# DLRM tower: the slots of the last two units are moved to z's partitions by products with identity columns, and ScalarE takes half of the last layer's ReLU

## The chip, the cores and the metric

One core of a Trainium2 chip. The metric is device time in microseconds of one execution of the whole program. The kernel before took 170.29 us (median of 3 runs, 169.97 to 170.59). TensorE is called PE, VectorE DVE, ScalarE ACT, GpSimd POOL and SyncE SP, as in the profile.

## The reference

For 512 samples, one row of 256 numbers is looked up in each of 32 tables. Per sample, all 496 dot products of two different rows are formed and joined with 16 dense numbers. Three dense layers follow (512, 256 and 1 outputs), the first two with bias and ReLU. All is fp32.

```python
e = jnp.stack([tbl_0[ids[:, 0]], ..., tbl_31[ids[:, 31]]], axis=1)   # [512, 32, 256]
dots = jnp.einsum('bnd,bmd->bnm', e, e)
z = dots[:, iu, ju]                                                  # iu < ju, [512, 496]
h = jnp.concatenate([z, dense_ctx], axis=1)                          # [512, 512]
h = jnp.maximum(h @ W_top1 + b_top1, 0.0)
h = jnp.maximum(h @ W_top2 + b_top2, 0.0)
y = h @ W_top3                                                       # [512, 1]
```

## The kernel before

**Tiles.** A tile is four samples by 32 fields, 128 rows of 256 numbers, one on each partition. The 512 samples make 128 tiles, two tiles a pair, eight tiles a unit (16 units), 32 tiles a batch (4 batches of 128 samples). For batches 0 and 1 four small tables are held on chip and looked up by products with one-hot columns (lines 612 to 625). All other rows are gathered by POOL, one indirect DMA per 128 rows.

**Stages.** PE transposes each gathered tile (`transpose`, line 573), DVE and ACT copy the result from PSUM to `xt` in turns, and PE multiplies each tile with itself (`product`, line 594). The result holds, for each of the four samples on its 32 partitions, a 32 x 32 block of dot products. For the last unit only these blocks are computed: a product of 128 rows by 32 columns for each group of 32 output partitions. Otherwise DVE and ACT take the blocks out of the full square (`take_blocks`). As the block is symmetric, a lane keeps 16 slots of its 32 products; DVE merges the upper half into the lower one by a predicated copy (`take_upper`, and `take_last` for the last unit), which leaves `slots`: partitions (sample j, lane), and per tile 16 slots.

**Spreading.** The first layer wants 128 partitions of contraction: slot (m, q), m and q from 0 to 3, is to lie on the partitions 32 q to 32 q + 31 of `z[:, m]`. So each cell (j, q) is a copy of 32 partitions by 32 elements, from the partitions of j to those of q (`spread`, line 339), 16 cells a unit. DVE takes 9 and ACT 7 of them. For unit 14 ACT takes 5 and POOL 11, for unit 15 DVE 8, ACT 7 and POOL 1 (lines 149, 150, 384, 385, 529, 566, 567).

**Layers.** Per chunk of 128 outputs of layer 1 there is one product with the dense context (`context`, line 663) and four with z (`layer1`, line 683), all accumulated in PSUM; ACT applies bias and ReLU. Layer 2 has two chunks of outputs (`layer2`), whose bias and ReLU DVE applies (`relu2`, line 440); layer 3 has one row of outputs (`layer3`), copied out by `keep_y`. The layers of batches 0 to 2 are worked in between the products of later tiles, by a plan made ahead. Those of the last batch stand at the end: PE writes the four contexts, then 14 transposes of the identity whose result nobody reads (line 744, `WARM`), waits in `z_complete` for all of z, and goes on with the layers, chunk by chunk. An fp32 product is two instructions in the trace, a transpose one.

**Order.** Each engine runs its own list in order, and semaphores join them. The last Gram products (`last_gram`, line 656) wait for the copies of the last two tiles, which wait for their gathers. Each of DVE, ACT and POOL adds to a semaphore of its own (`z_dve`, `z_act`, `z_pool`) when its cells of a unit are copied.

Of the kernel before, what the change touches and what calls it, by code (L numbers as in the profile page):

```python
# [9 lines left out]
ACT = mybir.ActivationFunctionType  # L10

P = 128
B = 512
F = 32
# [4 lines left out]
KH1, KH2 = H1 // P, H2 // P  # L19
J = P // F  # L20
TILES = B // J
UNIT = 8
UNITS = TILES // UNIT
# [3 lines left out]
S = F // 2  # L27
Q = 4
MM = S // Q
N = 128  # L30
WARM = 14

# [8 lines left out]
LAST = BATCHES - 1  # L43
# [18 lines left out]
ORDER = [FIRST] + list(range(FIRST)) + list(range(FIRST + 1, UNITS))  # L62
# [8 lines left out]
PAIRS = len(PAIR)  # L71
# [70 lines left out]
LAST_UNIT = UNITS - 1  # L142
# [3 lines left out]
CELLS = [(j, q) for j in range(J) for q in range(Q)]  # L146
DVE_CELLS, ACT_CELLS = CELLS[:9], CELLS[9:]

BEFORE_LAST_CELLS = [CELLS[:5], CELLS[5:]]
LAST_CELLS = [CELLS[:8], CELLS[8:15], CELLS[15:]]  # L150

LANE = np.arange(F)[:, None]
SLOT = np.arange(S)[None, :]

# [8 lines left out]
def dlrm_tower(nc, table, ids, eye, takes_upper, ctx_t, w1z, w1c, b1, w2, b2, w3, y):  # L163
    with ExitStack() as stack:
# [6 lines left out]
        def sem(name):  # L171
            return stack.enter_context(nc.semaphore(name))
# [4 lines left out]
        identity = sbuf("identity", [P, P])  # L177
        b1_sb = sbuf("b1_sb", [P, KH1])
        b2_sb = sbuf("b2_sb", [P, KH2])
# [15 lines left out]
        slots = sbuf("slots", [P, 2, UNIT, F])  # L195
        z = sbuf("z", [P, MM, B])
# [6 lines left out]
        h2_sb = sbuf("h2_sb", [P, KH2, N])  # L203
# [5 lines left out]
        gram_ps = [psum(f"gram_ps{i}", [P, UNIT, J, F]) for i in range(2)]  # L209
        mlp_ps = psum("mlp_ps", [P, 4, N])  # L210
        hot_ps = psum("hot_ps", [P, KD, len(HOT) * N])
# [29 lines left out]
        slots_ready = sem("slots_ready")  # L241
        z_dve = sem("z_dve")
        z_act = sem("z_act")
        z_pool = sem("z_pool")
        h1_done = sem("h1_done")
        h1_ready = sem("h1_ready")
        h2_done = sem("h2_done")
# [35 lines left out]
        def h2_ps(batch, n):  # L283
            if batch == LAST and n == 1:
                return hot_ps[:, 0, 0:N]
            return mlp_ps[:, 2 + n, :]
# [50 lines left out]
            sp.wait_ge(y_stored, 16)  # L337

        def spread(engine, copy, cells, done, u):

            engine.wait_ge(slots_ready, u + 1 if u < LAST_UNIT else u + 2)
            b, v = divmod(ORDER[u], BT // UNIT)
            for j, q in cells:
                held = slots[F * j:F * j + F, u % 2, :, 0:S].rearrange("p g (m q) -> p m g q", q=Q)
                if b in HOT:

                    to = z[F * q:F * q + F, :, samples(b)].rearrange("p m (g j v) -> p m g j v", j=J, v=J)[:, :, :, j, v]
                else:
                    to = z[F * q:F * q + F].rearrange("p m (g j) -> p m g j", j=J)[
                        :, :, UNIT * ORDER[u]:UNIT * (ORDER[u] + 1), j]  # L350
                last = copy(to, held[:, :, :, q])  # L351
            last.then_inc(done, 1)

        @block.gpsimd
        def _(pool):
            nc.gpsimd.iota(row_in_chunk[:], [[P, MOST]], base=0, channel_multiplier=1).then_inc(rows_in_chunk, 1)

            def gather(n, numbers):
                nc.gpsimd.indirect_dma_start(  # L359
                    rows[:, n % RING, :], None, table, bass.IndirectOffsetOnAxis(ap=numbers, axis=0),  # L360
                ).then_inc(rows_landed[n % RING], 16)

            for p in range(PAIRS):
                if p == 0 or p == PLAIN[UNIT // 2]:

                    pool.wait_ge(numbered, 1 if p == 0 else 3)
                if p >= RING // 2:

                    pool.wait_ge(transposed, p - RING // 2 + 1)
                b = PAIR[p][0]  # L370
                if b in HOT and PAIR[p][1:] == (0, 0):
                    pool.wait_ge(hot_numbered, HOT.index(b) + 1)
                for n in range(2):
                    if b in HOT:
                        v, i = PAIR[p][1:]
                        gather(2 * p + n, hot_number[:, HOT.index(b), 2 * v + n, i:i + 1])
                    else:
                        t = BT * b + 2 * PAIR[p][1] + n
                        gather(2 * p + n, row_number[:, t:t + 1])

            pool.wait_ge(transposed, PAIRS + 1)
            spread(pool, nc.gpsimd.tensor_copy, BEFORE_LAST_CELLS[1], z_pool, LAST_UNIT - 1)
            spread(pool, nc.gpsimd.tensor_copy, LAST_CELLS[2], z_pool, LAST_UNIT)

        def copy_pair(engine, copy, p):
            engine.wait_ge(transposed, p + 1)
# [35 lines left out]
        def _(dve):  # L424
# [15 lines left out]
            def relu2(batch, n):  # L440
                dve.wait_ge(b2_loaded, 16)

                dve.wait_ge(h2_done, batch * KH2 + (n + 1 if batch == LAST else KH2))
                nc.vector.tensor_scalar(h2_sb[:, n, 0:N], h2_ps(batch, n), b2_sb[:, n:n + 1], 0.0,
                                        ALU.add, ALU.max).then_inc(h2_ready, 1)
# [80 lines left out]
            dve.wait_ge(z_act, LAST_UNIT - 1)  # L526
            take_last(0, FIRST_SIX, GRAM_PAIRS - 1)
            take_last(1, LAST_TWO, GRAM_PAIRS)
            spread(dve, nc.vector.tensor_copy, LAST_CELLS[0], z_dve, LAST_UNIT)
            for n in range(KH2):  # L530
                relu2(LAST, n)
            keep_y(LAST)

        @block.scalar
        def _(act):
            def relu1(batch, n):
                act.wait_ge(b1_loaded, 16)

                act.wait_ge(h1_done, batch * KH1 + (n + 1 if batch == LAST else KH1))
                nc.scalar.activation(h1_sb[:, n, 0:N], h1_ps(batch, n), ACT.Relu,  # L540
                                     bias=b1_sb[:, n:n + 1]).then_inc(h1_ready, 1)

            def copy_hot(f):

                act.wait_ge(hot_done, f + 1)
                nc.scalar.copy(hot_xt[:, :, :, :, :, HOT_FIELD + f].rearrange("p h j k s -> p (h j) k s"),  # L546
                               field_ps(f).rearrange("p k (g s) -> p g k s", s=F)).then_inc(hot_copied, 1)

            for p in range(LAST_PAIR):
                if p % 2 == 1:  # L550
                    copy_pair(act, nc.scalar.copy, p)
                for f in range(HF):
                    if p == HOT_ENDS[f] + 1:
                        copy_hot(f)
                for u in ENDED[p]:
                    take_blocks(act, nc.scalar.copy, (2, 3), u, ALL, UNIT // 2 * (u + 1), blocks_ready)

                for u in ENDED[p - 1] if p else []:
                    if u < LAST_UNIT - 1:
                        spread(act, nc.scalar.copy, ACT_CELLS, z_act, u)  # L560
                for batch in range(LAST):
                    if p == TURN[batch] + RELU1:
                        for n in range(KH1):
                            relu1(batch, n)
            copy_last(act, nc.scalar.copy, 0)
            spread(act, nc.scalar.copy, BEFORE_LAST_CELLS[0], z_act, LAST_UNIT - 1)
            spread(act, nc.scalar.copy, LAST_CELLS[1], z_act, LAST_UNIT)
            for n in range(KH1):
                relu1(LAST, n)

        @block.tensor
        def _(pe):
# [83 lines left out]
            def last_gram():  # L656
# [3 lines left out]
                pe.wait_ge(last_xt_ready[1], 1)  # L660
                product(TILES - 1).then_inc(gram_ready, 1)

            def context(batch, n):
                pe.wait_ge(ctx_loaded, 32)
                if n == 0:

                    if batch:
                        pe.wait_ge(y_ready, batch)
                    else:
                        pe.wait_ge(hot_copied, HF)  # L670
                nc.tensor.matmul(h1_ps(batch, n), w1c_sb[:, n * P:(n + 1) * P], ctx_sb[:, samples(batch)],  # L671
                                 start=True, stop=False)

            def z_complete(batch):
                pe.wait_ge(w1_loaded, 16)

                units = max(map(ORDER.index, range(BT // UNIT * batch, BT // UNIT * (batch + 1)))) + 1
                pe.wait_ge(z_dve, units - (batch == LAST))
                pe.wait_ge(z_act, units)
                if batch == LAST:  # L680
                    pe.wait_ge(z_pool, 2)

            def layer1(batch, n):
                for m in range(MM):
# [13 lines left out]
            def layer3(batch):  # L698
                pe.wait_ge(w3_loaded, 16)
                for k in range(KH2):  # L700

                    pe.wait_ge(h2_ready, batch * KH2 + (k + 1 if batch == LAST else KH2))
                    last = nc.tensor.matmul(y_ps(batch), w3_sb[:, k:k + 1], h2_sb[:, k, 0:N], start=(k == 0),  # L703
                                            stop=(k == KH2 - 1))
                last.then_inc(y_done, 1)
# [31 lines left out]
            pe.wait_ge(last_xt_ready[0], 1)  # L737
            pe.wait_ge(last_xt_ready[1], 1)
            pe.wait_ge(blocks_ready, 2 * LAST_UNIT)
            for n in range(KH1):  # L740
                context(LAST, n)

            for _ in range(WARM):
                nc.tensor.transpose(hot_ps[:, 1, 0:N], identity[:], identity[:])  # L744
            z_complete(LAST)
            layer1(LAST, 0)
            for k in range(KH1):
# [47 lines left out]
```

## Time and profile before

| | |
|---|---|
| median of 3 runs | 170.29 us (169.97 to 170.59) |
| the profiled execution | 171.33 us, of which the span from first to last instruction 169.4 |
| PE | busy 150.4 us, 89% of the span |
| POOL | 117.1 us, 69% |
| DVE | 96.2 us, 57% |
| ACT | 71.5 us, 42% |
| granted clock of PE, mean | 0.980 |

The span is that of one execution with the profiler on. A row of the timeline gives the start of a group of like instructions, the time from its first start to its last end, engine and line, the operation, what is written and read, and the count; in brackets stands how long the engine had been idle and what ended that. [...]

### The profile page before, as it was taken

How to read it: one execution, taken by the hardware profiler on the slowest of the kernel's cores; microseconds unless marked ns; L12 is line 12 of the kernel's file. 1: busy time of each engine (PE TensorE's matmuls, PEld its weight loads, DVE VectorE, ACT ScalarE, POOL GpSimd, SP SyncE). 2: the span in 40 equal slices, each digit the busy share in tenths (PEclk: the TensorE clock that was granted, in tenths of full speed). 3: DMA queues.
4: the chain of work that ended last, by engine and by line, in shares of the span. 5: the costliest groups of instructions: out<-in, count | busy, mean ns of one | idle time of the engine just before them, and what ended most of it. 6: DMA issues, size and time to landing. Idle time of an engine off the chain costs nothing.

```text
span 169.4 us, 3342 instructions
## 1 busy us (share of the span) xinstructions
PE 150.4 (89%) x1242; PEld 139.1 (82%) x1242; DVE 96.2 (57%) x277; ACT 71.5 (42%) x191; POOL 117.1 (69%) x137
## 2 busy tenths in 40 slices
PE   0494999999999899999996999999699996996994
PEld 0233998888888799998995999999599996984992
DVE  2999439457222249999466546671838455734502
ACT  3000125424231617777555455561817344525420
POOL 3777777777777777777777777777777777774400
PEclk9999699999999999999999999999999999999699
DMA  1387969597973433334334333343343333432000
GB/s 31 93 234 240 276 174 307 156 329 221 345 211 94 121 97 105 115 95 107 113 96 116 100 105 115 93 121 100 99 120 95 106 112 97 115 102 66 2 4 0
DMA packets 11745, 22.14 MB, mean 131 GB/s; under 512 B 2582, under 2 KB 7728, under 8 KB 11601
## 3 DMA queue, kind: packets, MB, share of 16 engines
q0 software_dynamic: 5760, 15.74, 31.9%
q1 hardware_dynamic: 5969, 6.19, 11.9%
q8 instruction: 10, 0.16, 0.4%
q14 instruction: 6, 0.05, 0.1%
HBM read 21.92 MB, written 0.00 MB: 129 GB/s over the span
## 4 chain that ended last, share of the span: by engine, by line
PE 82%; DMA 6%; ACT 3%; issue 3%; POOL 3%; DVE 1%; ACTq 0%; DVEq 0%
PE gram_ps L603 32%; PE xt_ps L576 13%; PE mlp_ps L621 9%; PE hot_ps L621 8%; PE mlp_ps L685 7%; DMA rows<-in_table,row_number 5%; PE mlp_ps L693 4%; POOL rows L359 3%; ACT h_sb L540 2%; PE mlp_ps L671 2%; PE mlp_ps L703 1%; PE hot_ps L744 1%; DMA ids_sb<-in_ids 1%; PE gram_ps L685 1%; ACT hot_xt L546 1%
## 5 line engine op out<-in xcount | busy, mean ns | idle before, releaser
L359 POOL DMA_INDIRECT rows<-in_table,row_number x64 | 60.9, 951 | 21.3 <-issue 18.3
L359 POOL DMA_INDIRECT rows<-in_table,hot_number x56 | 53.1, 949 | 17.1 <-issue 16.2
L576 PE MATMUL xt_ps<-identity,rows 128*128 128x128 f32 x238 | 37.8, 282 | 10.3 <-DMA rows<-in_table,row_number 9.0
L576 PEld LDWEIGHTS xt_ps<-identity,rows 128*128 128x128 f32 x238 | 29.0, 145 | 14.9 <-issue 7.9
L603 PE MATMUL gram_ps<-hot_xt 128*128 128x128 f32 x256 | 31.6, 275 | 0.5 <-ACT hot_xt L546 0.5
L351 DVE COPY z<-slots 32x32 f32<-32x32 f32 x134 | 30.0, 224 | 2.1
L603 PEld LDWEIGHTS gram_ps<-hot_xt 128*128 128x128 f32 x256 | 30.0, 192 | 0.7 <-issue 0.7
L603 PE MATMUL gram_ps<-xt 128*128 128x128 f32 x224 | 29.7, 283 | 0.0
L351 ACT COPY z<-slots 32x32 f32<-32x32 f32 x110 | 27.0, 246 | 5.1 <-DVE slots L428 2.5
L603 PEld LDWEIGHTS gram_ps<-xt 128*128 128x128 f32 x224 | 27.9, 199 | 0.0
L393 DVE COPY hot_xt<-xt_ps 128x512 f32<-128x512 f32 x14 | 14.7, 1048 | 22.6 <-PE xt_ps L576 22.4
L393 ACT COPY hot_xt<-xt_ps 128x512 f32<-128x512 f32 x14 | 14.7, 1050 | 26.8 <-PE xt_ps L576 26.7
L418 DVE COPY slots<-gram_ps 32x256 f32<-32x256 f32 x30 | 12.4, 415 | 18.9 <-PE gram_ps L603 18.6
L418 ACT COPY slots<-gram_ps 32x256 f32<-32x256 f32 x30 | 10.9, 364 | 25.2 <-PE gram_ps L603 25.0
L399 ACT COPY xt<-xt_ps 128x512 f32<-128x512 f32 x15 | 8.8, 589 | 28.7 <-PE xt_ps L576 28.6
L399 DVE COPY xt<-xt_ps 128x512 f32<-128x512 f32 x16 | 11.0, 684 | 12.6 <-PE xt_ps L576 12.5
L621 PE MATMUL mlp_ps<-one_hot,hot_table 128*128 128x256 f32 (+2 forms) x72 | 17.0, 379 | 0.0
L621 PE MATMUL hot_ps<-one_hot,hot_table 128*128 128x256 f32 (+1 forms) x64 | 15.3, 379 | 0.0
L621 PEld LDWEIGHTS mlp_ps<-one_hot,hot_table 128*128 128x128 f32 (+2 forms) x72 | 13.1, 190 | 1.5
L685 PE MATMUL mlp_ps<-z,w1z_sb 128*128 128x128 f32 x104 | 13.7, 275 | 0.0
L685 PEld LDWEIGHTS mlp_ps<-z,w1z_sb 128*128 128x128 f32 x104 | 12.7, 192 | 0.0
L621 PEld LDWEIGHTS hot_ps<-one_hot,hot_table 128*128 128x128 f32 (+1 forms) x64 | 11.6, 191 | 1.3
(58 smaller groups left out, 96.4 us busy)
## 6 DMA issues: line engine op xcount, KB each, us to landing
hot_table<-in_table SPq DMA_DIRECT2D x3, 896.0 KB
hot_table<-in_table SPq DMA_DIRECT2D x1, 1152.0 KB
rows<-in_table,row_number POOLq DMA_INDIRECT x64, 2.8
w1z_sb<-in_w1z SPq DMA_DIRECT2D x1, 1024.0 KB, 6.4
rows<-in_table,hot_number POOLq DMA_INDIRECT x56, 2.8
w_sb<-in_w SPq DMA_DIRECT2D x1, 512.0 KB, 6.6
hot_table<-in_table SPq DMA_DIRECT2D x3, 104.0 KB
hot_table<-in_table SPq DMA_DIRECT2D x1, 98.0 KB
```

Of the source, the lines that this page charges most:

```text
L351: last = copy(to, held[:, :, :, q])
L359: nc.gpsimd.indirect_dma_start(rows[:, n % RING, :], None, table, bass.IndirectOffsetOnAxis(ap=numbers, axis=0),).then_inc(rows_landed[n % ...
L393: copy(to, held).then_inc(xt_ready[p % 2], 1)
L399: copy(xt[:, place % XT_RING], xt_ps[p % 2][:]).then_inc(xt_ready[p % 2], 1)
L418: last = copy(slots[F * j:F * j + F, u % 2, tiles, :], held)
L540: nc.scalar.activation(h1_sb[:, n, 0:N], h1_ps(batch, n), ACT.Relu, bias=b1_sb[:, n:n + 1]).then_inc(h1_ready, 1)
L576: done = nc.tensor.transpose(tile_ps(n)[:, k, :], rows[:, n % RING, k * P:(k + 1) * P], identity[:])
L603: done = nc.tensor.matmul(product_ps(t), x, x, start=(k == 0), stop=(k == KD - 1))
L621: done = nc.tensor.matmul(field_ps(f)[:, k, :], hot_table[0:r, CHUNK_AT[f] + c, k * P:(k + 1) * P], one_hot[0:r, f % 2, c].rearrange("p h ...
L671: nc.tensor.matmul(h1_ps(batch, n), w1c_sb[:, n * P:(n + 1) * P], ctx_sb[:, samples(batch)], start=True, stop=False)
L685: done = nc.tensor.matmul(h1_ps(batch, n), w1z_sb[:, m, n * P:(n + 1) * P], z[:, m, samples(batch)], start=False, stop=(m == MM - 1))
L693: last = nc.tensor.matmul(h2_ps(batch, n), w2_sb[:, k, n * P:(n + 1) * P], h1_sb[:, k, 0:N], start=(k == 0), stop=(k == KH1 - 1))
```

## The change

For units 14 and 15 the copies of 32 x 32 cells by DVE, ACT and POOL go. Instead PE multiplies: the stationary operand is the 32 columns of the identity that pick the partitions of sample j, the moving one the slots (m, q) of all tiles, and the result goes to the partitions of q in PSUM. That is 16 products a unit, written by `move`. One copy of 128 partitions by 128 elements then brings a unit to `z`: by ACT for unit 14, by DVE for unit 15. The contexts of chunks 2 and 3 are written after the second move, as the first uses their bank. Of the 14 transposes of the identity 2 are left. In the last batch ACT applies bias and ReLU to the second half of layer 2, under a semaphore of its own, and DVE to the first.

```diff
-WARM = 14
+WARM = 2
...
-BEFORE_LAST_CELLS = [CELLS[:5], CELLS[5:]]
-LAST_CELLS = [CELLS[:8], CELLS[8:15], CELLS[15:]]
...
-            pool.wait_ge(transposed, PAIRS + 1)
-            spread(pool, nc.gpsimd.tensor_copy, BEFORE_LAST_CELLS[1], z_pool, LAST_UNIT - 1)
-            spread(pool, nc.gpsimd.tensor_copy, LAST_CELLS[2], z_pool, LAST_UNIT)
+        def moved_ps(u):
+            bank = gram_ps[u % 2][:, 0].rearrange("p j f -> p (j f)") if u < LAST_UNIT else hot_ps[:, 1, 0:P]
+            return bank.rearrange("p (j m g) -> p j m g", j=J, m=MM)
+
+        def copy_moved(engine, copy, u):
+            engine.wait_ge(moved, u - LAST_UNIT + 2)
+            tiles = slice(UNIT * ORDER[u], UNIT * (ORDER[u] + 1))
+            copy(z[:].rearrange("p m (t j) -> p j m t", j=J)[:, :, :, tiles], moved_ps(u)).then_inc(z_last[u - LAST_UNIT + 1], 1)
...
-            spread(dve, nc.vector.tensor_copy, LAST_CELLS[0], z_dve, LAST_UNIT)
-            for n in range(KH2):
-                relu2(LAST, n)
+            copy_moved(dve, nc.vector.tensor_copy, LAST_UNIT)
+            relu2(LAST, 0)
             keep_y(LAST)
...
-            spread(act, nc.scalar.copy, BEFORE_LAST_CELLS[0], z_act, LAST_UNIT - 1)
-            spread(act, nc.scalar.copy, LAST_CELLS[1], z_act, LAST_UNIT)
+            copy_moved(act, nc.scalar.copy, LAST_UNIT - 1)
             for n in range(KH1):
                 relu1(LAST, n)
+
+            act.wait_ge(b2_loaded, 16)
+            act.wait_ge(h2_done, LAST * KH2 + KH2)
+            nc.scalar.activation(h2_sb[:, 1, 0:N], h2_ps(LAST, 1), ACT.Relu, bias=b2_sb[:, 1:2]).then_inc(h2_last_ready, 1)
...
+            def move(u):
+                pe.wait_ge(slots_ready, u + 1 if u < LAST_UNIT else u + 2)
+                for j in range(J):
+                    for q in range(Q):
+                        done = nc.tensor.matmul(moved_ps(u)[F * q:F * q + F, j].rearrange("p m g -> p (m g)"),
+                                                identity[:, F * j:F * j + F],
+                                                slots[:, u % 2, :, 0:S].rearrange("p g (m q) -> p m g q", q=Q)[:, :, :, q],
+                                                start=True, stop=True)
+                done.then_inc(moved, 1)
...
-                pe.wait_ge(z_dve, units - (batch == LAST))
+                units = min(units, UNITS - 2)
+                pe.wait_ge(z_dve, units)
                 pe.wait_ge(z_act, units)
                 if batch == LAST:
-                    pe.wait_ge(z_pool, 2)
+                    pe.wait_ge(z_last[0], 1)
+                    pe.wait_ge(z_last[1], 1)
...
-                    pe.wait_ge(h2_ready, batch * KH2 + (k + 1 if batch == LAST else KH2))
+                    if batch == LAST and k == 1:
+                        pe.wait_ge(h2_last_ready, 1)
+                    else:
+                        pe.wait_ge(h2_ready, batch * KH2 + (1 if batch == LAST else KH2))
...
             pe.wait_ge(blocks_ready, 2 * LAST_UNIT)
-            for n in range(KH1):
-                context(LAST, n)
+            move(LAST_UNIT - 1)
+            context(LAST, 0)
+            context(LAST, 1)
             for _ in range(WARM):
-                nc.tensor.transpose(hot_ps[:, 1, 0:N], identity[:], identity[:])
+                nc.tensor.transpose(hot_ps[:, 0, 0:N], identity[:], identity[:])
+            move(LAST_UNIT)
+
+            pe.wait_ge(z_last[0], 1)
+            context(LAST, 2)
+            context(LAST, 3)
             z_complete(LAST)
             layer1(LAST, 0)
```

## Rows read from the trace of the kernel before

**Rows 1.** The page's chain that ended last, shares by engine.

```profile
PE 82%; DMA 6%; ACT 3%; issue 3%; POOL 3%; DVE 1%; ACTq 0%; DVEq 0%
```

**Rows 2.** The chain of waits near its end: start us, us, what.

```profile
158.89 1.93 PE hot_ps L744 x14
160.81 0.89 PE mlp_ps L685 x8
```

**Rows 3.** Timeline of PE, 152 to 162 us.

```profile
152.21 0.46 PE L608 MATMUL gram_ps<-xt 128*32 128x32 f32 x32
...
154.03 0.41 PE L576 MATMUL xt_ps<-identity,rows 128*128 128x128 f32 x2 [0.78 <-DMA rows<-in_table,row_number]
155.28 0.41 PE L576 MATMUL hot_ps<-identity,rows 128*128 128x128 f32 x2 [0.84 <-DMA rows<-in_table,row_number]
...
156.21 0.67 PE L608 MATMUL xt_ps<-xt 128*32 128x32 f32 x31
156.81 0.80 PE L671 MATMUL mlp_ps<-ctx_sb,w1c_sb 128*128 128x128 f32 x2
157.83 1.06 PE L671 MATMUL gram_ps<-ctx_sb,w1c_sb 128*128 128x128 f32 x4
158.68 2.13 PE L744 MATMUL hot_ps<-identity 128*128 128x128 f32 x14
160.65 1.06 PE L685 MATMUL mlp_ps<-z,w1z_sb 128*128 128x128 f32 x8
```

**Rows 4.** Timeline of DVE, POOL and ACT, 152 to 160 us.

```profile
152.83 0.30 DVE L428 COPY_PREDICATED slots<-upper_sb,slots 128x128 f32<-128x128 int32 x1
...
155.76 3.20 POOL L351 COPY z<-slots 32x32 f32<-32x32 f32 x12 [2.42 <-PE hot_ps L576]
157.27 0.19 DVE L438 COPY_PREDICATED slots<-upper_sb,xt_ps 128x32 f32<-128x32 int32 x1
157.50 1.79 ACT L351 COPY z<-slots 32x32 f32<-32x32 f32 x7 [1.28 <-DVE slots L438]
157.50 1.92 DVE L351 COPY z<-slots 32x32 f32<-32x32 f32 x8
```

**Rows 5.** Half-microsecond windows: length, busy (instructions) by engine, PEclk, DMA share, GB/s.

```profile
156.00:156.50 0.50, 0.50 (x65) 0.50 (x57) 0.22 (x1) 0.22 (x1) 0.42 (x3) 0.65 0.17 33
156.50:157.00 0.50, 0.50 (x29) 0.44 (x20) 0.38 (x2) 0.00 (x0) 0.42 (x3) 0.50 0.00 0
159.50:160.00 0.50, 0.50 (x7) 0.50 (x6) 0.00 (x0) 0.00 (x0) 0.00 (x0) 0.94 0.00 0
```

**Rows 6.** Lines L608, L407, L436, L399, L393: min/median/max ns, or busy us, mean ns.

```profile
L608 PE MATMUL xt_ps<-xt x32: 241/241/250, 156.2 to 156.6; 128*32 128x32 f32 x32
L407 ACT COPY xt<-xt_ps x1: 372/372/372, 154.5 to 154.5; 128x256 f32<-128x256 f32 x1
L436 DVE COPY slots<-gram_ps x1: 258/258/258, 156.6 to 156.6; 128x96 f32<-128x96 f32 x1
L407 DVE COPY xt<-hot_ps x1: 424/424/424, 155.8 to 155.8; 128x256 f32<-128x256 f32 x1
L399 DVE COPY xt<-xt_ps 128x512 f32<-128x512 f32 x16 | 11.0, 684 | 12.6 <-PE xt_ps L576 12.5
L393 DVE COPY hot_xt<-xt_ps 128x512 f32<-128x512 f32 x14 | 14.7, 1048 | 22.6 <-PE xt_ps L576 22.4
```

**Rows 7.** Timeline of the layers' ReLUs and what stands around the last one.

```profile
161.80 0.37 ACT L540 ACTIVATE h_sb<-mlp_ps,b_sb 128x128 f32<-128x128 f32 x1 [2.52 <-PE mlp_ps L685]
...
165.89 0.46 PE L693 MATMUL mlp_ps<-h_sb,w_sb 128*128 128x128 f32 x2 [0.16 <-ACT h_sb L540]
166.46 0.35 DVE L444 TENSOR_SCALAR h_sb<-mlp_ps,b_sb 128x128 f32<-128x128 f32 x1 [7.04 <-PE mlp_ps L693]
166.72 0.34 DVE L444 TENSOR_SCALAR h_sb<-hot_ps,b_sb 128x128 f32<-128x128 f32 x1
166.96 0.60 PE L703 MATMUL mlp_ps<-h_sb,w_sb 128*1 128x128 f32 x4 [0.38 <-DVE h_sb L444]
```

More of the change, by code:

```diff
@@ L243, in dlrm_tower @@
         z_act = sem("z_act")
-        z_pool = sem("z_pool")
+        moved = sem("last_units_moved")
+        z_last = [sem("z_14"), sem("z_15")]
+        h2_last_ready = sem("h2_last_ready")
         h1_done = sem("h1_done")
@@ L339, in spread @@
         def spread(engine, copy, cells, done, u):
-            engine.wait_ge(slots_ready, u + 1 if u < LAST_UNIT else u + 2)
+            engine.wait_ge(slots_ready, u + 1)
             b, v = divmod(ORDER[u], BT // UNIT)
```

## The prediction

> **What bounds the kernel now.** I read the chain of waits first: TensorE (PE) carries 82% of it [rows 1]. Its last part shows where this change can act [rows 2]: among its pieces are 1.93 us of 14 dummy transposes of the identity, just ahead of the last batch's first layer. So the chain says that PE bounds this stretch. But those 14 compute nothing; they fill the time until z is ready. The timeline of the other engines tells how long z takes [rows 4]: the merge of the last unit's slots ends at 157.46 (157.27 + 0.19), then DVE copies 8 cells until 159.42 and ACT 7 until 159.29; POOL is done at 158.96. z could have been used at 159.42 + 0.15 = 159.57 (0.15: the gap from the end of a DVE piece at 166.81 to PE's answer at 166.96 [rows 7]). The first product with z starts at 160.65 [rows 3]. So 1.08 us lie between z and its use, filled by dummies.
>
> [...] At the low level a wide instruction (128 columns moving) takes 0.85 / 4 = 0.213 (157.83 to 158.68) us of PE [rows 3], at the high one 0.89 / 8 = 0.111 [rows 2].
>
> **The change, step by step.** Base: the profiled execution, 171.33 us, of which 169.4 are span and 1.93 lie around it. The shown median, 170.29, is 1.04 lower; I take the change as a difference and set it on the median.
>
> *Removed:* the 12 cells of POOL, 12 of ACT and 8 of DVE for units 14 and 15 [rows 4], 12 of the 14 dummies, and the wait for POOL. After the merge of unit 15, 1.92 us of small DVE copies leave the path to z.
>
> *Added on PE:* two moves. Each is 16 fp32 products of 128 slots partitions by 32 columns, two instructions each as everywhere here, 32 instructions. Nearest row: the last Gram products, equally 128 rows by 32 columns, going round the four groups of output partitions [rows 3, 6]. At the low clock 31 of them take 0.67 us with 0.24 of their own length, so (0.67 - 0.24) / 30 = 0.014 us apart, and one move holds PE for 32 x 0.014 = 0.45 us; its result stands 0.24 after its last start. At the high clock it is (0.46 - 0.20) / 31 = 0.0084 apart, 0.27 a move (0.20 estimated, somewhat under the 0.24). Lower bound 0.27 a move. Upper bound: the operand is read 128 bytes apart from element to element, which no PE row shows. The nearest row is a copy that scatters its 512 elements that far apart: 1048 ns against 684 for the one that doesn't, 1.53 times [rows 6]. With 1.53 a move is 0.69. I take 0.45: at the low clock PE asks for elements half as fast, and the DVE copies of z read the slots with that same step at 1.92 / 8 = 0.24 us for 32 elements [rows 4], where the line through DVE's contiguous copies (below) would give 158 + 32 x 1.04 = 191 ns: at most 0.05 dearer, with POOL and ACT copying beside them.
>
> [...]
>
> *Path of PE after* (last Gram product starts at 156.21 + 30 x 0.014 = 156.64):
> - Move of unit 14: 156.65 to 157.10. Its slots have been merged since 153.13 [rows 4], so nothing is waited for.
> - Back to wide: 156.81 - 156.64 = 0.17 [rows 3], so 157.27. Four context instructions instead of eight: the eight took 1.87 (156.81 to 158.68) with a slow first one; less 0.85 for four is 1.02, so 158.29.
> - Two dummies, 2 x 0.213: 158.72. The merge of unit 15 is over at 157.46, so move 15 doesn't wait; cover 1.2 us.
> - To narrow again, 0.15 (0.10 to 0.38; the opposite switch cost 0.17): 158.87. Move of unit 15, 0.45: last start 159.32, result 159.56.
> - DVE starts its one copy 0.11 later (165.89 + 0.46 = 166.35 to 166.46 [rows 7]): 159.67. Its length, 128x128 out of PSUM: 258 ns for 96 elements and 424 for 256 [rows 6] give 1.04 ns an element, 291 ns; times 1.53, for its writes to z 16 bytes apart, it would be 0.45; 0.26, what 96 elements take, is the lower end. I take 0.30, near the contiguous one: 159.97.
> - PE sees it 0.15 later: **160.12**, against 160.65. Beside it, contexts 2 and 3 (four wide instructions) start at 159.49; if the clock is back at 159.6 as in the trace they end by 160.1, so they don't add. At the low clock they would end at 160.5.
>
> The queue behind the new wait: PE's contexts 2 and 3 wait for ACT's copy of unit 14. It can start at 157.45; a copy twice as wide takes ACT 0.37 [rows 6], so done by 157.82, 1.6 us ahead of need. ACT's next work, the first ReLU, ran at 161.80 [rows 7] and moves forward with the product it waits for. DVE has nothing queued behind move 15 but the last ReLU at 166.46. POOL loses its last work, and nobody waits for POOL now. The gathers, the DMA queues and all up to 156.6 are untouched.
>
> *The last ReLU:* DVE does both halves at 166.46 and 166.72, the second ending at 167.06 [rows 7]. DVE began the second 0.09 ahead of its first one's end, so that one didn't hold it up by much. ACT takes 0.37 for a ReLU of this size [rows 7] where DVE takes 0.34; started at the same 166.72 it ends at 167.09. The third layer's four instructions start at 166.96 and run 0.11 apart (as wide ones do), so the second half is wanted at about 167.18 - 0.15 = 167.03: both are 0.03 to 0.06 late. I put the edit at 0 (-0.05 to +0.05).
>
> Sum: 160.12 - 160.65 = -0.53 us; everything after keeps its pace at the high clock. Profiled execution 170.8 (span 168.9), median 170.29 - 0.53 = **169.76 us**, -0.3%.
>
> **The rivals.**
> 1. *The clock doesn't fall there, or later.* Nothing in the code fixes the moment of the fall, and another execution may have it elsewhere. If it stays high, before's last narrow Gram product comes 31 x (0.014 - 0.0084) = 0.2 earlier, z stands at 159.22 and PE starts at 159.37; after goes 156.45 + 0.27 + 0.10 + 0.45 + 0.22 + 0.10 + 0.27 = 157.86, + 0.20 + 0.11 + 0.30 + 0.15 = 158.62. Gain 0.75: **169.5**. A fall that comes later gives something between, as before has more dummies to slow. For it: the timed runs are 0.7 to 1.4 below the profiled one.
> 2. *The strided operand slows PE.* Each move 0.69 to 0.9 instead of 0.45: 0.5 to 0.9 later: **170.2 to 170.65**, take 170.4. For it: the scattering copy; against it: the small copies with that read step cost at most 0.05 more.
> 3. *The clock comes back later, slower side.* In the trace it rose at about 159.6 with PE wide and busy from 156.8. Now 64 narrow instructions, three switches and 6 wide ones stand in that stretch, and no row shows a rise after such a mixture; it may not come until after the layers have begun. To price it I let the low level last as long again as it did here (156.2 to 159.6, so until 163.0): contexts 2 and 3 end at 160.5, and the 2.5 us from there do the work of 1.3 (0.111 / 0.213), so 1.2 are lost. The last result then is 160.5 - 160.65 + 1.2 = 1.05 later: **171.3**. It decides if PE is still at 0.50 past some 160.6. Against it: PE has no gap over 0.4 us in my path, and before's rise came without one too.
> 4. *It doesn't do what it says*: the copy of unit 15 waits for something else, or a move takes a wide instruction's 0.213 each (32 x 0.213 = 6.8 us). The Gram row excludes the second unless the order of the groups matters.
>
> **How the numbers follow.** Forecast 0.50 (own range 169.5 to 170.0), rival 1 0.15, rival 2 0.17, rival 3 0.15, rival 4 0.03. A change under 0.3% (0.5 us) can't be told from none. The forecast lies on that line: 0.30 of its 0.50 falls on faster, with rival 1's 0.15 and a little of rival 2 that is 0.47. Rival 3 and the dear end of 2 give slower 0.19. The rest, 0.34, is no change. Range 169.1 to 170.9: it holds the forecast, rivals 1 and 2, and leaves out rival 3 and rival 4.
>
> **What would show it.** In the trace after: 32 narrow instructions of each move within 0.7 us including the last one's length (rival 2: over 0.9); the DVE copy 0.26 to 0.45 us; no PE idle before move 15; the first product with z 1.2 to 1.4 us after the first narrow instruction of move 15 starts; the granted clock at 1.00 by then (rival 3: 0.50 at that product). ACT's half of the last ReLU ends within 0.05 us of where DVE's did. The forecast is wrong if the time from the last Gram product to the first product with z isn't some 3.5 us, from 4.0.

## The result: 1.2% slower, and the profile after

The change made the kernel slower: 172.46 us median (171.25 to 173.80, 10 runs) against 170.32 (169.92 to 171.29, 10 runs), a ratio of 1.0116 with a 95% interval of 1.0079 to 1.0153. The forecast was 169.76 with a range of 169.1 to 170.9, so time and direction were both wrong. The profiled execution after took 171.81 us with a span of 170.0, which is 0.65 under its median; the one before took 171.33, which was 1.01 over its own. So the two traces lie 0.48 apart where the medians lie 2.14 apart, and a like stretch has to be compared at a like clock (below). The clock is PEclk of the profile, the granted one as a share of full speed; high stands here for 1.00 and low for 0.50. Ratios here and below are worked out from the runs, slow ones left out, and not from the two medians, from which they can differ by 0.002.

The timeline of PE after, the answer to [rows 3] (start, us from first start to last end, engine, line, operation, count, idle before it and what ended it). Line 614 is the narrow Gram product, 675 the move, 689 the context, 768 the dummy transpose, 705 the first layer:

```profile
155.28 0.41 PE L582 MATMUL hot_ps<-identity,rows 128*128 128x128 f32 x2 [0.78 <-DMA rows<-in_table,row_number]
155.62 0.75 PE L614 MATMUL gram_ps<-xt 128*32 128x32 f32 x63
...
156.20 0.48 PE L614 MATMUL xt_ps<-xt 128*32 128x32 f32 x31
...
156.64 0.63 PE L675 MATMUL gram_ps<-slots,identity 128*32 128x32 f32 x27
...
158.77 0.29 PE L675 MATMUL gram_ps<-slots,identity 128*32 128x32 f32 x5 [1.51 <-issue]
...
159.54 0.38 PE L768 MATMUL hot_ps<-identity 128*128 128x128 f32 x2
159.85 0.70 PE L675 MATMUL hot_ps<-slots,identity 128*32 128x32 f32 x32
160.48 0.71 PE L689 MATMUL gram_ps<-ctx_sb,w1c_sb 128*128 128x128 f32 x4
160.62 0.38 DVE L389 COPY z<-hot_ps 128x128 f32<-128x128 f32 x1 [3.19 <-PE hot_ps L675]
...
161.15 1.13 PE L705 MATMUL mlp_ps<-z,w1z_sb 128*128 128x128 f32 x8
```

Read it beside [rows 3]. The last gather's transposes start at 155.28 in both, and up to 156.1 the kernels run alike; then the clock falls in the trace of the kernel before and stays up in this one. The first move starts at 156.64, and after 27 of its 32 instructions PE stands still for 1.51 us. The chain of waits shows the same stretch (start, us, what):

```profile
156.68 0.59 PE gram_ps L675 x27
157.26 1.51 issue
158.77 0.29 PE gram_ps L675 x4
```

"issue" means that nothing in the profile releases the instruction. And indeed there is nothing to wait for: in `move` the only wait stands ahead of the first of the 16 products, and this gap stands in the middle of the 14th, between its two instructions. PE idle for 1.51 us without a semaphore, in the middle of a group of like instructions: that made me suspect the supply of instructions. Short windows hold a second trace of that. Their last two columns are the busy share of the DMA engines and GB/s:

```profile
155.00:156.20 1.20, 0.92 (x68) 0.78 (x68) 0.40 (x1) 0.00 (x0) 0.00 (x0) 1.00 0.00 0
156.20:156.30 0.10, 0.10 (x34) 0.10 (x22) 0.02 (x1) 0.00 (x0) 0.00 (x0) 1.00 0.67 164
156.30:160.00 3.70, 2.19 (x92) 1.76 (x85) 0.81 (x4) 0.40 (x1) 0.00 (x0) 1.00 0.00 0
160.00:160.10 0.10, 0.10 (x17) 0.10 (x15) 0.00 (x0) 0.00 (x0) 0.00 (x0) 1.00 0.89 164
```

The last gather landed at 155.15 (152.38 + 2.77, from the chain of waits), yet these windows show 164 GB/s x 0.1 us = 16.4 KB from 156.2 and as much from 160.0; the profile lists one packet in each. A packet's whole time stands in the window in which it starts: from 156.2 that is 0.67 x 16 engines x 0.1 us = 1.07 us in a window of 0.1, with a share of 0.00 in the 3.7 us behind it. A window of 0.01 us from 156.24 on holds the start, so this packet ends at 157.32. The kernel before has such a packet too: 33 GB/s x 0.5 us = 16.5 KB between 156.0 and 156.5 [rows 5]; wide instructions follow there from 156.81, and its timeline shows no idle time of PE up to 161.

The page of the profile names the queue, and the packets of the kernel after fit it:

```profile
q8 instruction: 10, 0.16, 0.4%
```

Ten packets, 0.16 MB: 16 KB each, the size of the windows' transfer. How many instructions a packet holds isn't printed; I put it at 256, an estimate from the packets of all runs. PE's program holds 2711 instructions by my count (a product of fp32 is two weight loads and two matmuls, a transpose one of each, and 123 waits, branches and the like); the kernels with 2825, 2850, 2918 and 2966 below show 11 packets, those with 2744 and fewer show 10. If a packet comes for each full block, a block is between 2744 / 11 = 249 and 2825 / 11 = 257 instructions long; 2711 is 10.6 times 256.

The granted clock is 1.00 in each of these rows, where before it was at 0.50 from 156.2 to 159.6 [rows 5]. So this was not my rival of a late clock.

### The profile page after: what moved, and what is told of

Its sections match the earlier page's. It is cut to its first block, busy times and chain, and to the rows that moved or that the text cites. A ratio compares the mean times of both kernels' runs of the same rounds, so it can differ in the third digit from the quotient of the medians.

```text
span 170.0 us, 3417 instructions
## 1 busy us (share of the span) xinstructions
PE 149.5 (88%) x1294; PEld 137.4 (81%) x1294; DVE 93.8 (55%) x269; ACT 69.3 (41%) x181; POOL 114.3 (67%) x125
## 4 chain that ended last, share of the span: by engine, by line
PE 50%; POOL 26%; issue 11%; DMA 5%; DVE 3%; ACT 3%; ACTq 0%; DVEq 0%; POOLq 0%
POOL rows L358 26%; PE gram_ps L609 24%; PE xt_ps L582 8%; PE mlp_ps L705 7%; PE mlp_ps L713 4%; DMA rows<-in_table,hot_number 3%; ACT h_sb L543 2%; PE mlp_ps L689 2%; DVE hot_number L487 2%; DMA rows<-in_table,row_number 2%; PE mlp_ps L726 1%; DMA ids_sb<-in_ids 1%; PE gram_ps L705 1%; DVE hot_ids_apart L475 1%; ACT slots L422 1%
## 5 line engine op out<-in xcount | busy, mean ns | idle before, releaser
L350 DVE COPY z<-slots 32x32 f32<-32x32 f32 x126 | 27.8, 221 | 2.0
L350 ACT COPY z<-slots 32x32 f32<-32x32 f32 x98 | 24.1, 245 | 3.7 <-DVE slots L432 2.5
```

## The experiments

Theory S (supply): PE's instructions come in blocks of 256, as estimated above. A block is fetched over DMA while PE works through the one ahead of it. Over wide instructions (0.111 us for a pair of a load and a matmul [rows 2], so 14 us for 256) it would be there long before it is wanted. Over narrow ones (0.008 us a pair for the Gram products at 152.21 [rows 3], 0.015 for the move: (0.63 - 0.24) / 26) 256 instructions are gone in under 2 us. The change adds 128 narrow instructions behind 192 others. Theory R: the gap belongs to the moves themselves, to their strided operand or the bank that they write. Twelve kernels in three groups of four; each group shared a chip and the runs of the kernel before, which had medians of 171.19, 170.66 and 170.63 there. Each ratio is to those.

**Shift the ends of the blocks by 24 instructions.** The short products are put where PE waits for its first gather anyway:

```diff
             pe.wait_ge(identity_loaded, 16)
+            for i in range(6):
+                j = i % J
+                nc.tensor.matmul(hot_ps[F * j:F * j + F, 1, 0:F], identity[:, 0:F], identity[:, 0:F], start=True, stop=True)
             for p in range(LAST_PAIR):
```

> The kernel after, with 24 more short PE instructions (6 products of 32x32) at the very start, where PE waits for its first gather until 6.1 us. Theory S (supply): PE's instructions come in blocks of 16 KB by the instruction DMA queue; the gap of 1.51 us in the trace after stands where one block ends and the next has not come, since the block was entered only after the last waits for gathers (155.3) and was used up by short instructions at 157.26. 24 instructions earlier the block is entered before those waits (about 152.2), so the gap vanishes (under 0.2 us) and the time falls by 1.5 us or more, to 169.0 to 170.3. Theory R (read pattern): the gap is something of the moves themselves, their strided operand or their bank; then it stays at 1.5 us within the first move and the time stays at 172.0 to 172.9.

Measured: 172.58 us, ratio 1.0077 [1.0043, 1.0112]. The gap is gone and the time is not. The chain of this kernel:

```profile
152.47 3.89 DMA rows<-in_table,row_number
156.36 0.14 issue
156.49 0.41 PE hot_ps L582 x2
```

The last gather took 3.89 us from its issue, against 2.77 in the kernel after (152.38 to 155.15) and the same 2.7 to 2.8 wherever no fetch met it. Four windows show what met it:

```profile
153.60:153.90 0.30, 0.30 (x4) 0.15 (x2) 0.27 (x2) 0.30 (x1) 0.00 (x0) 1.00 0.00 0
153.90:154.00 0.10, 0.09 (x1) 0.00 (x0) 0.10 (x1) 0.06 (x1) 0.00 (x0) 1.00 0.75 164
154.00:154.90 0.90, 0.41 (x2) 0.20 (x2) 0.78 (x2) 0.34 (x1) 0.00 (x0) 1.00 0.46 137
154.90:156.00 1.10, 0.00 (x0) 0.00 (x0) 0.00 (x0) 0.03 (x1) 0.00 (x0) 1.00 0.05 7
```

A fetch of 16 KB starts at 153.9 and the last gather's 48 packets at 154.1; some of these end only at 155.9. The packet of 16 KB took 1.20 us, to 155.15, and two of the gather's 4 KB packets start only at 155.13 and 155.56, where all the others of 4 KB had ended by 154.91. That these two waited behind it is my reading of the times; the trace doesn't tell which packets shared an engine. So the shift moved the fetch onto the one gather that everything waits for, 1.1 us lost in place of 1.5. In this execution the clock fell too, after PE's idle time of 2.03 us, and stood at 0.50 from 156.8 to 160.2, here in the first move:

```profile
158.10:159.00 0.90, 0.90 (x53) 0.83 (x43) 0.79 (x4) 0.06 (x1) 0.00 (x0) 0.50 0.00 0
```

From its first Gram product to the first product with z it took 4.78 us, where the kernel with 140 pads below, at the high clock, takes 3.75. So the late gather is not the whole of what was lost here. Both theories missed the collision: I had thought of where a block ends, not of what its fetch collides with. But theory R, which said that the gap stays, is out.

**Shift them by 208** (52 products in place of 6).

> The same with 208 instead of 24 short instructions at the start (52 products). Theory S: the end of a block now falls some 208 instructions earlier, among the Gram products at about 155.9, and the next end within the second move or just ahead of it, entered at 155.9 and used up by about 157.6: a gap appears there, of 1 to 2 us, and none in the first move; time 171.0 to 172.8. Theory R: gap in the first move as before, time 172.0 to 172.9 plus nothing for the pads, as PE idles there.

Measured: 170.94 us, ratio 1.0000 [0.9977, 1.0023]. No gap in the first move, and a small one in the second, where theory S had put it, though 1 to 2 us were expected and it was some 0.4 (the move took 1.07 us instead of 0.69):

```profile
156.36 0.69 PE L675 MATMUL gram_ps<-slots,identity 128*32 128x32 f32 x32
...
157.84 1.07 PE L675 MATMUL hot_ps<-slots,identity 128*32 128x32 f32 x32
```

**Control: the kernel before with the 24.** The same edit on before.

> Control: the kernel before with the same 24 short instructions at the start. Both theories: no gap before and none now, time within 0.3% of before (169.8 to 170.8). If it is faster or slower by more, the pads do something of their own and the comparison of the padded kernels has to be read against this one.

Measured: 171.36 us, ratio 1.0030 [1.0000, 1.0060]. No gap of supply in its trace; its last gather took 2.75 us. The pads alone cost 0.3%, by the interval between nothing and 0.6%, so they don't explain the 0.8% of the kernel after with them, though perhaps a part.

**The moves read contiguous elements, no pads.**

```diff
-                                                slots[:, u % 2, :, 0:S].rearrange("p g (m q) -> p m g q", q=Q)[:, :, :, q],
+                                                slots[:, u % 2, 0, :],
```

> The kernel after, with the moves' moving operand read as 32 contiguous elements in place of the slots 128 bytes apart; the last two units of z then hold other numbers, and the number of instructions is the same. Theory S: the gap of about 1.5 us stays where it is; the moves' instructions come 0.008 us apart in place of 0.016, so each move is 0.2 to 0.3 us shorter and the time 0 to 0.5 us below the kernel after. Theory R (read pattern): the gap goes with the pattern and the time falls by over 1.5 us, to below 171.0.

Measured: 173.35 us, ratio 1.0132 [1.0102, 1.0162]. The gap stays, at the same instruction, with another operand:

```profile
156.99 0.61 PE L675 MATMUL gram_ps<-slots,identity 128*32 128x32 f32 x27
159.16 0.32 PE L675 MATMUL gram_ps<-slots,identity 128*32 128x32 f32 x5 [1.57 <-issue]
```

That settles against theory R a second time. The time wasn't below the kernel after, as both theories had it. In this execution the clock was low as well:

```profile
156.00:158.80 2.80, 1.59 (x115) 1.49 (x106) 1.06 (x5) 0.00 (x0) 0.00 (x0) 0.50 0.03 6
158.80:162.50 3.70, 3.34 (x47) 2.88 (x47) 0.38 (x1) 0.39 (x1) 0.00 (x0) 0.50 0.02 4
```

Before was low only from 156.2 to 159.6; here PE was still at 0.50 three microseconds later, after it had stood idle for 1.57 us in between. So where the clock falls ahead of the moves, the gap may cost twice, by itself and by a clock that returns later, which would be rival 3's price. That the gap kept the clock low is my reading of one trace and isn't shown by itself.

**Shift by 140** (35 products).

> The kernel after with 140 short PE instructions at the start. With 208 the gap in the first move was gone and a smaller one, some 0.4 us, stood in the second move; with 24 the fetch of a block ran at 153.95 to 155.15 and the last gather came 1.1 us later. Theory S (supply, and the place of the fetch): with 140 the ends of blocks fall in the middle of the last Gram products and in the first layer, the fetches some 5 us ahead of the last gather and after it, so neither a gap nor a late gather: 0.3 to 0.5 us below the kernel with 208, ratio to before 0.995 to 0.998. Rival: the pads at the start act in another way (the clock, the start); then the time is like that with 24, a ratio of 1.004 to 1.012.

Measured: 170.06 us, ratio 0.9975 [0.9953, 0.9997]. No gap, the last gather took 2.83 us, PE's next fetch starts at 157.0 and nothing waits for it:

```profile
155.64 0.75 PE L614 MATMUL gram_ps<-xt 128*32 128x32 f32 x63
...
156.66 0.69 PE L675 MATMUL gram_ps<-slots,identity 128*32 128x32 f32 x32
...
158.14 0.68 PE L675 MATMUL hot_ps<-slots,identity 128*32 128x32 f32 x32
158.74 0.71 PE L689 MATMUL gram_ps<-ctx_sb,w1c_sb 128*128 128x128 f32 x4
159.39 1.13 PE L705 MATMUL mlp_ps<-z,w1z_sb 128*128 128x128 f32 x8
```

**Shift by a whole block, 256** (64 products).

> The kernel after with 256 short PE instructions at the start, a whole block (64 products). Theory S: the ends of blocks stand where they stood without pads, so the gap of 1.5 us is back in the first move at the same instruction (the 28th of 32, give or take one or two), a fetch of 16 KB starts at about 156.2, and the ratio to before is 1.008 to 1.016. Rival: what helped with 140 and 208 was that more work stood at the start, or less PE idle; then 256 does as well, no gap and a ratio under 1.002.

Measured: 172.43 us, ratio 1.0101 [1.0065, 1.0138]. This is the test that I trust most. More pads than in any other kernel, and the gap is back where it was, one instruction off:

```profile
156.19 0.65 PE L675 MATMUL gram_ps<-slots,identity 128*32 128x32 f32 x28
158.33 0.29 PE L675 MATMUL gram_ps<-slots,identity 128*32 128x32 f32 x4 [1.49 <-issue]
```

24, 140 and 208 take the gap out of the first move, 256 puts it back: its place has the period of a block. The count says it more sharply. Of each of these windows the end lies in the gap, so that its first two counts are the matmuls and weight loads that PE had started by then, in the kernel after, with 256 and with 208:

```profile
0.00:158.00 158.00, 140.67 (x1195) 129.74 (x1196) 92.78 (x266) 67.03 (x175) 114.28 (x125) 0.99 0.47 140
0.00:157.60 157.60, 141.94 (x1324) 130.25 (x1324) 92.60 (x266) 67.02 (x175) 113.93 (x125) 1.00 0.46 140
0.00:158.30 158.30, 143.52 (x1323) 130.82 (x1324) 93.25 (x266) 67.44 (x176) 114.17 (x125) 1.00 0.46 140
```

These are 2391, 2648 and 2647, and the kernel with contiguous elements has 2391 again. So the gap in the second move with 208 stands 256 instructions behind the one in the kernel after, as the one with 256 does, within one. The packets agree: in the three kernels with the long gap the 16 KB packet ends at 157.32, 157.74 (contiguous) and 156.89 (256), and PE's next instruction follows 1.45, 1.42 and 1.44 us later; with 208 the packet ends at 156.78, and PE goes on at 158.37, 1.59 later. The kernel before reaches a count of 2391 only at 161.1, 3.3 us behind the end of its packet at 157.78.

**Control: the kernel before with the 140.**

> Control: the kernel before with the same 140 short instructions. Theory S: it had no gap to lose, ratio 0.998 to 1.002, so that the 0.9975 of the kernel after with 140 is the change's own worth. Rival: the pads help any kernel (the clock, where fetches fall); ratio 0.996 to 0.998, and the change is worth nothing.

Measured: 170.32 us, ratio 0.9990 [0.9971, 1.0009]. The pads give before nothing that can be told from zero. The kernel after with them has 0.9975 [0.9953, 0.9997], and the two intervals overlap: what the change is worth by itself, without the gap, is about 0.15% (0.9975 against 0.9990), and its sign is not settled by these two.

**Only the ReLU half on ACT,** in the kernel before (the edit is the change's last part alone).

> The kernel before with only the second half of the last ReLU of layer 2 given to ACT. Forecast of the prediction: no difference (-0.05 to +0.05 us), ratio 0.998 to 1.002. Rival: the edit has its own cost, 0.1 us or more.

Measured: 170.82 us, ratio 1.0005 [0.9981, 1.0029]: no difference, as forecast. Its trace is also the one of before's order at the high clock all through the end, which the profile before didn't have:

```profile
155.37 0.75 PE L612 MATMUL gram_ps<-xt 128*32 128x32 f32 x63
...
157.36 1.69 PE L751 MATMUL hot_ps<-identity 128*128 128x128 f32 x14
159.28 1.13 PE L689 MATMUL mlp_ps<-z,w1z_sb 128*128 128x128 f32 x8 [0.23 <-DVE z L352]
```

There the dummies don't hold PE up: it waits 0.23 us for z after them.

**Only fewer dummies,** in the kernel before.

```diff
-WARM = 14
+WARM = 2
```

> The kernel before with 2 in place of 14 dummy transposes, nothing else. By the trace of before, z is there 1.08 us ahead of its first product, so if the clock does as it did the time falls by up to 1.0 us (ratio 0.994 to 0.998). Rival: the dummies carry the clock back to its high level; with PE idle until z stands it comes back later and the time rises by 0.5 to 1.5 us (ratio 1.003 to 1.009).

Measured: 170.38 us, ratio 0.9984 [0.9965, 1.0003]. Not settled between no difference and a small gain; the loss that the rival expected is excluded. Its trace was at the high clock, where PE only waits longer (1.52 us) for z, with its first product 3.88 us after the Gram products began, as against 3.91 with 14 dummies. The 1.08 us that I read from the trace before were there only at the low clock.

**The stride by itself: 140 pads and contiguous elements.** Both edits together.

> The kernel after with 140 short instructions and the moves reading 32 contiguous elements; the last two units of z hold other numbers. It measures what the strided operand costs by itself at the high clock: a move of 32 took 0.68 to 0.69 us with it, the Gram products 0.46 for as many. If it is the stride, each move takes 0.46 to 0.50 and the time falls 0.4 us below the kernel with 140 pads; if it is something else (writes into one bank), it stays at 0.68.

Measured: 169.66 us, ratio 0.9955 [0.9934, 0.9976]. The median is 0.40 us under that of the kernel with 140 pads, but the two intervals overlap, and by the ratios it is 0.2%; the moves settle it:

```profile
156.76 0.46 PE L675 MATMUL gram_ps<-slots,identity 128*32 128x32 f32 x32
...
158.01 0.46 PE L675 MATMUL hot_ps<-slots,identity 128*32 128x32 f32 x32
```

0.46 us each instead of 0.69 and 0.68. So the operand with 128 bytes from element to element costs 0.22 us a move at the high clock. At the low clock it cost little: a contiguous move took 0.66 (the second one of the contiguous kernel without pads, 161.00 on), a strided one 0.71 (the first one of the kernel with 24 pads, 158.18 on).

**A version that beats both.** The move of unit 14 goes into PE's wait for the second last gather, all four contexts follow the Gram products, there are no dummies, and 120 short instructions stand at the start (30 products):

```diff
-WARM = 2
+WARM = 0
...
                 if p == LAST_PAIR - 1:
+                    move(LAST_UNIT - 1)
                     last_transposes()
...
-            move(LAST_UNIT - 1)
             context(LAST, 0)
             context(LAST, 1)
+            pe.wait_ge(z_last[0], 1)
+            context(LAST, 2)
+            context(LAST, 3)
...
             move(LAST_UNIT)
-
-            pe.wait_ge(z_last[0], 1)
-            context(LAST, 2)
-            context(LAST, 3)
```

> The kernel after with the move of unit 14 put into PE's wait for the second last gather (it could start at 153.1), the four contexts right after the last Gram products, no dummies, and 120 short instructions at the start. Theory S: no gap from supply, 64 instructions fewer in the dense stretch; the first product with z at 158.7 to 159.3 at the high clock, as against 159.5 with 208 pads, and ratio to before 0.990 to 0.996. Rival: the time is held by the clock, which falls all the same, and the ratio is 0.996 to 1.000.

Measured: 169.38 us (169.22 to 169.46), ratio 0.9920 [0.9891, 0.9950]. It is faster than before by 0.8%, and its runs lie closer together than any others.

```profile
153.51 0.68 PE L675 MATMUL gram_ps<-slots,identity 128*32 128x32 f32 x32
154.12 0.44 PE L582 MATMUL xt_ps<-identity,rows 128*128 128x128 f32 x2
155.12 0.41 PE L582 MATMUL hot_ps<-identity,rows 128*128 128x128 f32 x2 [0.56 <-DMA rows<-in_table,row_number]
...
157.53 0.69 PE L675 MATMUL hot_ps<-slots,identity 128*32 128x32 f32 x32
158.79 1.13 PE L705 MATMUL mlp_ps<-z,w1z_sb 128*128 128x128 f32 x8 [0.57 <-DVE z L389]
```

The first move costs nothing on the path, and it fills the first of the two idle stretches (0.78 and 0.84 us [rows 3]) that stood ahead of the fall of the clock in the trace before; here the clock did not fall at the end. That this is why it stayed up isn't shown: in the traces with 140 pads and with the ReLU half on ACT it stayed up as well, the latter with both idle stretches (0.72 and 0.86 us) as they were.

**The same without the pads.**

> The early move without the pads. By the count of instructions a block would end at the early move's start (153), its fetch fall on the last gather (from 154.1), and that gather come up to 1.1 us late, as with 24 pads: ratio 0.996 to 1.002. If the place of the fetch doesn't matter, it is as fast as with 120 pads (0.990 to 0.994).

Measured: 172.51 us, ratio 1.0111 [1.0075, 1.0147], slower than I expected. The gather's transposes come at 156.89, after 1.59 us of idle time: the fetch of a block (154.59 to 155.55) fell on the last gather, whose packets took from 154.53 to 156.31 instead of some 0.75 us. With that idle time the clock was at a mean of 0.74 from 156.0 to 158.8 and of 0.73 from 158.8 to 162.5. 120 instructions that compute nothing are worth some 3.1 us here (169.38 against 172.51), or 1.9% by the ratios (0.9920 and 1.0111).

**All together.** From the first Gram product of the last two tiles to the first product with z, from the timelines:

```
                                        first Gram   first z   us     gap of PE     clock there
before                                    155.62     160.65    5.03   none          0.50 to 159.6
before's order (ReLU half on ACT)         155.37     159.28    3.91   none          1.00
before with 140 pads                      155.99     159.91    3.92   none          1.00
before with 24 pads                       155.54     160.15    4.61   none          0.50 to 158.4
after                                     155.62     161.15    5.53   1.51, move 1  1.00
256 pads                                  155.18     160.68    5.50   1.49, move 1  1.00
contiguous, no pads                       155.65     162.54    6.89   1.57, move 1  0.50
24 pads                                   156.84     161.62    4.78   none          0.50 to 160.2
208 pads                                  155.34     159.48    4.14   0.4, move 2   1.00
140 pads                                  155.64     159.39    3.75   none          1.00
140 pads, contiguous                      155.75     159.08    3.33   none          1.00
early move, 120 pads                      155.46     158.79    3.33   none          1.00
early move, no pads                       157.23     161.92    4.69   none          0.50 to 160.8
```

At the high clock the kernel after needs 5.53 - 3.91 = 1.62 us more than before's order, and at the low one 6.89 - 5.03 = 1.86 (the contiguous kernel stands in for after there). That is most of the 2.14 between the medians. The rest, 0.3 to 0.5, isn't taken apart.

## Why the prediction was wrong, step by step

- **The step that failed** is "Move of unit 14: 156.65 to 157.10", and with it the sentence that nothing is waited for. It began at 156.64, as said (by luck: the Gram products ran faster, at the high clock, and the switch took longer), and ended at 159.06 (158.77 + 0.29). From the last Gram product, started at 156.48, to the first product with z it took 4.67 us and not some 3.5. I counted what the two moves hold of PE's time, 0.45 us each, and not that they are 128 instructions, of a supply that comes some 256 at a time. My path had PE waiting on semaphores and on itself alone. The runs put 1.5 us there: gone with 140 instructions more ahead, back with 256. The page of the profile before had the row of the instruction queue (10 packets, 0.16 MB), and I passed it over. That the gathers stay untouched held in the kernel after (2.77 us against 2.75 for the last one), but not as a rule: with 24 pads a fetch fell on it. Behind the gap the path ran as forecast: no idle time ahead of the move of unit 15, and the first product with z 1.30 us after that move's start, where 1.2 to 1.4 was said.
- **The price of a move** was 0.45 us at the low clock and 0.27 at the high one. Measured at the high clock 0.69, less the 0.24 of its last instruction (consecutive ones overlap, 32 of 0.24 us in 0.69): 0.45, which is 0.18 more than the 0.27 of rival 1. The contiguous one took 0.46 - 0.20 = 0.26, as worked out from the Gram products. So the row was the right neighbour for the count and shape and the wrong one for the operand. That the measured 0.45 is also the number of the forecast is luck, as the forecast meant it for the low clock. Rival 2 had the right mechanism, a stride that slows PE, and too high a price: 0.69 to 0.9 held for each move. The argument that the low clock hides the stride held (0.71 against 0.66).
- **The gain.** -0.53 was worked out against one execution in which the clock was low for the very stretch that held 14 dummies. At the high clock the dummies are covered by the copies of z, and the change without its gap takes 3.75 against 3.91: a gain of 0.16 where rival 1 had 0.75. Of the 0.59 missing, 2 x 0.18 are the moves, 0.08 the DVE copy, and 0.15 are left, which isn't taken apart: the first switch from Gram to move took 0.16 where I had given 0.01 (156.64 less 156.48), other switches were longer too, and before's own order took 3.91 where rival 1's sum gives 3.75 (159.37 less 155.62).
- **DVE's copy** took 0.38 us, in the range of 0.26 to 0.45, above the 0.30 taken. ACT's copy of unit 14 took 0.40 and would have had 1.6 us of cover; in the profile after it ended at 159.52, ahead of its use at 160.48.
- **The last ReLU**: nothing, as said. ACT's half ended at 167.61 (167.24 + 0.37), and alone the edit gave a ratio of 1.0005.
- **The rivals.** The slower side was given 0.19, nearly all to a clock that returns late (171.3). The time went beyond even that, by another cause: in the profile after the clock stood at 1.00 throughout the end, and only the trace of the contiguous kernel shows the gap and the low clock together. None of my rivals had the gap. "It doesn't do what it says" asked what a move's instruction takes, not whether it is there.
- **The range** left out rival 3, and the measured 172.46 lies 1.6 us over its upper end. It had been built from costs of instructions only.

What stays open: what exactly starts a fetch. In the long wide stretches of the kernel after, seven fetches from 49.5 to 139.0 us start 216 to 265 matmuls and weight loads apart, 242 in the mean, to which its waits and branches (123 of 2711) add some 11. In the kernel before with 24 pads it started at 155.87, and in the kernel after with the same 24 at 153.95, with the same products and transposes ahead of it, though the kernel before had come to the transposes behind its 32 narrow products earlier (152.16 against 153.33). So my count alone doesn't tell the time of the fetch. Open too is what fills the 1.4 to 1.6 us between the end of the packet and PE's next instruction.

## What to carry to other kernels

Count instructions as well as microseconds where an engine works through many short ones: here 256 short PE instructions went by in under 2 us, by the estimate above, where PE's next instruction came 2.5 us after the start of a fetch, and a gap marked "issue" in the middle of like instructions, without a wait, was its sign. If such a burst can't be avoided, shift it against the ends of the blocks by short instructions where the engine is idle, measure more than one shift, and see that no fetch falls on a transfer that the end waits for (3.89 us here for a gather of 2.77). And before a gain is taken from idle or dummy time in one trace, ask at which clock that trace stood there: 1.08 us of slack at the low clock were none at the high one.

## What the runs showed of the hardware that I had not expected

- The profile lists PE's supply of instructions as packets of 16 KB in a queue beside those of the data (q8, 10 packets, 0.16 MB). From the start of the packet at 156.2 to PE's next instruction at 158.77 it took 2.5 us, of which the packet itself took 1.07. In the contiguous kernel these were 156.27, 159.16, 2.9 and 1.47.
- With one such packet beside it, a gather of 128 rows took 3.89 us from its issue, against 2.77 without.
- A move whose operand has 128 bytes between elements took 0.69 us at a granted clock of 1.00, a contiguous one 0.46 (32 instructions each; without the last one's length 0.45 against 0.26, 1.7 times), and at a clock of 0.50 nearly the same (0.71 against 0.66).
